# A small language-model layer on one core: the last four logit shifts of the second sequence all on VectorE, each ahead of a slot tile of the first

## The edit

Tiles (1, 6) and (1, 7) go from GpSimd's list of shifts to VectorE's. VectorE does the shifts of tiles 4 to 7 one each ahead of the first sequence's four slot tiles; before, it did the shifts of tiles 4 and 5 behind the first and the second. `xs_factors` and `choose` stay on GpSimd. The buffers, ScalarE's and TensorE's queues, and the first sequence's shifts are as they were.

```diff
-        ON_POOL = [(0, 2), (0, 3), (0, 6), (0, 7), (1, 6), (1, 7)]
+        ON_POOL = [(0, 2), (0, 3), (0, 6), (0, 7)]
...
             for j in range(PAIRS):
                 xs_factors(0, j)
-            for x in ON_POOL[4:]:
-                shift(*x)
...
             for j in range(PAIRS):
+                shift(1, 4 + j)
                 xsT_tiles(0, j)
-                if j < 2:
-                    shift(1, 4 + j)
```

## What the kernel has to compute

```python
logits = jnp.einsum('bmd,npd->bmnp', x, phi_n)
D = jax.nn.softmax(logits, axis=1)                            # over the tokens
C = jax.nn.softmax(logits.reshape(bsz, m, n * p), axis=-1)    # over the slots
Xs = jnp.einsum('bmd,bmnp->bnpd', x, D)
hdn = _layernorm(Xs, ln_g[:, None, :], ln_b[:, None, :])
hdn = jnp.einsum('bnpd,ndh->bnph', hdn, w1) + b1[:, None, :]
hdn = jax.nn.gelu(hdn, approximate=False)
Ys = jnp.einsum('bnph,nhd->bnpd', hdn, w2) + b2[:, None, :]
Y = jnp.einsum('bsd,bms->bmd', Ys.reshape(bsz, n * p, d), C)
```

## Baseline

| | before |
|---|---|
| median of 3 runs | 426.64 us (426.57 to 428.3) |
| profiled execution, its own time | 428.21 us |
| its span | 426.4 us |
| TensorE matmul busy | 412.2 us (97%) |
| VectorE busy | 314.0 us (74%) |
| ScalarE busy | 250.2 us (59%) |
| GpSimd busy | 165.9 us (39%) |
| chain that ended last: PE / DVE / ACT / POOL | 85% / 5% / 3% / 3% |

### Profiler output for the unedited kernel

How to read it: one execution, slowest core, us unless ns; L and a number is a source line. 1 busy time by engine, 2 the same in 40 slices (tenths; PEclk the granted TensorE clock), 3 DMA queues, 4 the chain that set the end, 5 groups by cost and what they waited for, 6 DMA issues and landing times.

```text
span 426.4 us, 8502 instructions
## 1 busy us (share of the span) xinstructions
PE 412.2 (97%) x3106; PEld 343.3 (81%) x3106; DVE 314.0 (74%) x842; ACT 250.2 (59%) x454; POOL 165.9 (39%) x235
## 2 busy tenths in 40 slices
PE   8899999999999999999999999999899999999996
PEld 5577767788899898888889888899775778778796
DVE  6799973885799798878888987677876555445464
ACT  4687744798545457644225757988768543453320
POOL 5886110774311942200003870023633945545200
PEclk9999999999999999999999999999999999999999
DMA  3226300201000000000000050007629999994005
GB/s 105 62 65 209 102 2 10 102 2 31 2 1 2 0 2 0 3 0 2 0 2 3 0 221 2 1 2 280 275 102 374 423 423 422 419 422 194 2 2 148
DMA packets 9880, 47.07 MB, mean 110 GB/s; under 512 B 1584, under 2 KB 4272, under 8 KB 5616
## 3 DMA queue, kind: packets, MB, share of 16 engines
q1 hardware_dynamic: 7584, 43.21, 26.0%
q0 software_dynamic: 864, 2.36, 1.9%
q10 hardware_dynamic: 1392, 0.96, 0.7%
HBM read 44.96 MB, written 1.57 MB: 109 GB/s over the span
## 4 chain that ended last, share of the span: by engine, by line
PE 85%; DVE 5%; ACT 3%; POOL 3%; issue 2%; DMA 0%; ACTq 0%; POOLq 0%; DVEq 0%
PE ps L1113 8%; PE ps L1217 5%; PE ps L1043 5%; PE ps L1284 5%; PE ps L1246 4%; PE ps L1263 3%; PE ps L1022 3%; PE ps L1047 3%; PE ps L1278 3%; PE ps L1287 2%; PE ps L811 2%; PE ps L712 2%; PE ps L1093 2%; PE ps L1094 2%; PE ps L1096 2%
## 5 line engine op out<-in xcount | busy, mean ns | idle before, releaser
L2162 DVE TENSOR_TENSOR res<-ps,res 128x192 f32<-128x192 f32 x112 | 35.5, 353 | 32.5 <-PE ps L1287 26.6
L581 POOL TENSOR_SCALAR ve<-mv 128x1 f32<-128x1 f32 x32 | 10.7, 336 | 83.3 <-DVE mv L1989 53.4
L1517 ACT CAST et<-ps 128x512 fp32r<-128x512 f32 x32 | 17.2, 591 | 35.0 <-PE ps L1022 35.0
L1509 ACT ACTIVATE zz<-zz,nmx 128x1024 f32<-128x1024 f32 x16 | 18.4, 1152 | 19.5 <-DVE nmx L1965 19.4
L1640 ACT CAST ech<-ps 128x1024 fp32r<-128x1024 f32 x12 | 12.2, 1013 | 29.5 <-PE ps L1263 29.5
L1284 PE MATMUL ps<-yh,ech 128*128 128x384 f32 x96 | 28.2, 374 | 0.0
L2004 DVE CUSTOM_DVE_ANT_0 ec<-ps,zero 128x1024 f32<-128x1024 f32 x16 | 19.5, 1221 | 9.2 <-PE ps L1097 9.2
L1043 PE MATMUL ps<-V,et 128*128 128x384 f32 x128 | 25.3, 339 | 0.4 <-ACT et L1517 0.4
L1972 DVE TENSOR_TENSOR etl<-ps,et 128x512 fp32r<-128x512 f32 x32 | 20.6, 684 | 6.2 <-ACT et L1517 6.1
L641 POOL TENSOR_TENSOR xve<-xve,mhalf 128x2 f32<-128x2 f32 x8 | 7.4, 921 | 43.5 <-DVE xve L2079 43.5
L1217 PE MATMUL ps<-w1r,xsT 128*32 128x384 f32 x256 | 24.0, 492 | 0.0
(11 more groups left out here) (329 smaller groups left out, 1314.8 us busy)
## 6 DMA issues: line engine op xcount, KB each, us to landing
w1r<-in_p_w SPq DMA_DIRECT2D x16, 1152.0 KB, 10.2
w2r<-in_p_w SPq DMA_DIRECT2D x16, 1152.0 KB, 8.7
phT<-in_p_phi SPq DMA_DIRECT2D x1, 1024.0 KB, 4.7
wT<-in_p_qkv SPq DMA_DIRECT2D x1, 774.0 KB, 4.5
out<-res SPq DMA_DIRECT2D x3, 192.0 KB, 2.9
out<-res ACTq DMA_DIRECT2D x3, 192.0 KB, 3.5
wpn<-in_p_wpn SPq DMA_DIRECT2D x1, 516.0 KB, 4.1
wpT<-in_p_wp SPq DMA_DIRECT2D x1, 512.0 KB, 3.8
```

Of the source, the lines that this page charges most:

```text
L1509: sc.activation(zz[:, i % 2, :], zz[:, i % 2, :], ACT.Exp, bias=nmx[:, i:i + 1], accum_out=rsum[:, i:i + 1]).then_inc(m["e_ready"], 1)
L2162: v.tensor_tensor(res[:, i, :], bank(5 + q % 3)[:, part * D:(part + 1) * D], res[:, i, :], ALU.add).then_inc(m["yp_taken" if part or tp == ...
```

## Measured

New time over old: 0.9972, so close to no change.

| | before | changed |
|---|---|---|
| median of 12 executions each, side by side | 426.73 us (426.57 to 428.3) | 425.69 us (425.64 to 425.81) |
| ratio | | 0.9972, 95% interval 0.9963 to 0.9981 |
| profiled execution, its own time | 428.21 us | 425.77 us |
| its span | 426.4 us | 423.9 us |

The kernel became 1.0 us faster (0.24% of the median; 0.28% by the ratio, in which the longest executions weigh too), where 2.4 us were forecast. Of the 12 executions of before ten took 426.57 to 426.76 us, one 427.46 and one 428.3 us. The two profiled executions stand 2.4 us apart.

A forecast was written before the change was run, and what follows sets the result against it. TensorE, accumulating the second sequence's slot sums, was taken as the limit but for two stalls; removing them (2.1 us by waits, 2.5 by issue) gave 426.64 - 2.4 = 424.2 us, range 423.4 to 425.6.

The forecast's parts named there:

- the term for the stalls: TensorE, second sequence's slot sums: both stalls ahead of tiles 6 and 7 go, 2.1 us by waits, 2.5 us by issue.
- the chance of more than 0.5% faster: Whole kernel: faster by over 0.5% was given 0.6, within 0.5% 0.36, slower 0.04.
- a fixed cost of the overlap: VectorE's last shift, started at 299.6 beside GpSimd's two, needs 3.42 us where a shift needs 1.22 us.
- The schedule after the change: VectorE shifts 4 to 7 at about 292.9, 297.1, 299.7, 302.4; exponentials 4 to 7 end near 298, 300.5, 302.8, 305.
- how the two waits of the profiled execution came about: TensorE stands 0.93 and 1.16 us ahead of tiles 6 and 7 for ScalarE's exponentials, late because the shifts are late.
- the rest moved up as a whole: After the stage, statistics, norms, slot transposes and experts with their weight loads hang on TensorE and move up with it.
- The way to a slower kernel: VectorE shifts still cost 3.42 us between slot tiles, tile 7's exponential comes 3 us later: 429.7 us; slower had chance 0.04.

The follow-up runs named there:

- the small delay: Three one-column writes on GpSimd between its wait for tile 2 and its shift of tile 6, against the kernel before: 426.63 us, before beside it 428.34 us; ratio 0.9956.

## Looking back

### Why the prediction was wrong, and where it was right

**The main cause of the result.** The prediction took off the median a stall that the median did not have. It read 2.4 us of stall from a profiled execution of before that took 428.21 us, while the median of before was 426.73 us in the comparison; a typical execution there can have lost only about 1.0 us of TensorE time in this stage, and that is what was won.

Behind the difference is a race in the kernel before. Near 299.6 us VectorE's shift of tile 5 and GpSimd's shift of tile 6 start within 0.03 us of each other, and the one that starts first runs at its own speed while the other stands. With GpSimd first (2.36 us, no longer than its four shifts of the first sequence, 2.37 to 2.40 us), VectorE's shift took 3.42 us instead of 1.22; that held up ScalarE's exponential of tile 5 and, in its queue, those of tiles 6 and 7, and TensorE waited 0.93 and 1.16 us. With VectorE first (1.22 us), made so by three tiny writes on GpSimd and no new dependency, GpSimd's shift took 3.43 us, TensorE waited 0.72 us, once, for tile 7, and the kernel took 426.63 us. The changed kernel took 425.69 us and, measured again later, 425.66 us.

So 426.63 - 425.66 = 0.97 us is what the change brings where VectorE is first, and the comparison measured 426.73 - 425.69 = 1.04 us. In the later comparison, where before took 428.34 us, the level of its first profile, with GpSimd first, the same change was worth 2.7 us (ratio 0.9932, 0.9911 to 0.9953). That before's own executions at 426.7 us have VectorE first was not seen: the three profiles of before took 428.21, 428.9 and 429.0 us. It is inferred from the kernel with VectorE made first by an added wait (426.9 us), the one with the small delay (426.63 us), and the one with GpSimd made first, which reproduced the times that before had beside it (428.3 us and up). Profiling itself does not explain the 1.5 us: the changed kernel took 425.77 us when profiled and 425.69 in the median, and executions of before that were not profiled took 428.1 us and more.

**The step that failed: the term for the stalls, set against the wrong base.** The prediction added the waits of the profiled execution, 2.1 us by the waits and 2.5 by issue, and took 2.4 us off the median of 426.64 us. That execution's own time was 428.21 us, 1.57 us above this median, and that stood beside the profile; of the three timed executions one had taken 428.3 us, so both levels were in sight. Taken off its own time the same sum gives 428.21 - 2.4 = 425.8 us, and the changed kernel's profiled execution took 425.77 us. The stall of a median execution, by this reckoning, is the profiled one less the 1.5 us by which it was longer, about 1.0 us; with VectorE made first by the small delay it measured 0.97 us. The measured 425.69 us lies just above the range that went to 425.6 us, and the chance of more than 0.5% faster should have been small.

**What marked it in the rows.** GpSimd's shift started at 299.61 and VectorE's at 299.64, one of 3.42 us against a median of 1.22 us for the same form. When two operations start so close and one pays for it, the other outcome is to be priced too. The prediction read the 3.42 us as a fixed cost of the overlap. On this the Trainium skill bears, page "SBUF — State Buffer", section "Who interferes with whom": a VectorE instruction with two SBUF inputs contends with a GpSimd instruction that reads SBUF, and "Issue order, not op shape, decides who blocks". The traces agree: 3.42 us with GpSimd first, 1.22 with VectorE first. They also agree on the inputs: with VectorE's shifts of 4 and 5 put ahead of the slot tiles and GpSimd's two left in place, the multiplication that reads PSUM kept its 0.75 us for two beside GpSimd's shift, and the addition with both inputs in SBUF took 2.17 us in place of 0.76.

**What was right.** The schedule after the change, and how the two waits of the profiled execution came about. Shifts of tiles 5 to 7 were forecast for 297.1, 299.7 and 302.4 and began at 297.20, 299.80 and 302.39. The exponential of tile 7 was to end near 305 and ended at 304.70. Both waits went, the rest moved up as a whole, and nothing was given back: 110.3 us from the experts' first weight matmul to the end before, 110.2 after. The way to a slower kernel, VectorE shifts of 3.42 us between the slot tiles, did not come about; the longest took 1.224 us. (The 429.7 us named for it was 3 us on top of 426.64, which makes 429.6.)

**Which part of the change pays.** The order. With only the order changed and GpSimd's two shifts left to it, the kernel took 425.9 us: VectorE is through with tile 5 before GpSimd starts, so the race is gone, and VectorE's blocked slot tiles (2.17 and 2.23 us in place of 0.76) hold nobody up. With only the move, each shift behind its slot tile, it took 427.19 us, more than the 426.63 us with VectorE first, because the shift of tile 7 ended at 306.06 while TensorE needed its exponential at about 305.9. The move adds about 0.2 us to the order (425.9 against 425.66 us): without it TensorE's 84 matmuls of this stretch take 14.12 us, with it 13.89.

**What stays open.** In the first comparison ten of twelve executions of before took 426.6 to 426.8 us, in the later ones none of 38. What sets the two starts 0.03 us one way or the other was not found. They do not wait for the same thing: GpSimd's shift is released when TensorE has consumed tile 2, VectorE's comes up in its queue behind the second slot tile. In all three profiles of before GpSimd's starts 2.92 us behind TensorE's first matmul of tile 2 and VectorE's 2.95 us, so no profile shows this distance vary. That such an order does vary between executions of the unchanged kernel is shown at another place: near 235.9 us GpSimd's small operations started ahead of VectorE's shifts in one profile (235.47 against 235.85 us) and behind them in another (236.02 against 235.90), which in the end cost TensorE a wait of 0.62 us. The one execution of before at 427.46 us in the first comparison may be such a one; it was not profiled.

### What to carry to other kernels

Before a stall is taken off a median, put the profiled execution's own time beside that median: the profile here was 1.57 us above it, and 1.4 us of the 2.4 us forecast were not there to be won. Where VectorE's instruction has both inputs in SBUF, GpSimd's reads SBUF too, and the two come up at nearly the same time, they are a race: here the loser took 3.42 us in place of 1.22 (VectorE) or 3.43 in place of 2.36 (GpSimd). Look at their starts, price both outcomes, and order them so that the one on the critical path is through first. Such a reordering (425.9 us) was worth more here than moving the work to the faster engine behind the same neighbours (427.19 us).

### What the hardware showed that was not expected

Short waits of TensorE can cost more than themselves. In 14 of the 38 later executions of before, which took 429.8 us or more, the mean granted clock was 0.996, in the others 0.999 to 1.000. None of these was profiled, but one of the same time was, 430.19 us, of the kernel with GpSimd forced to be first. In it TensorE had just waited 1.10 and 1.16 us, with four matmuls between; then the granted clock was 0.50 from 309 to 312 us, 1.2 GHz, and 28 matmuls took 6.52 us in place of 4.84. The Trainium skill, page "TensorE: Matmul & The Clock Gate", section "What's actually happening", has the same two clocks and has them follow from how busy TensorE was just before; the 0.50 behind the waits agrees. The same two waits do not always bring it: in five of ten executions of that kernel the time shows no such loss, and the three profiles of before, with waits of 0.93 and 1.16 us, kept a granted clock of 1.00 and took 4.84 us for the 28 matmuls. Of the three kernels whose profile shows one wait in this stage, of 0.72 to 1.19 us (VectorE forced first, the small delay, all four shifts on VectorE but each behind its slot tile), none of the 22 executions took over 427.9 us.
